# Source numbers of a GNN's gather: odd groups spread over the partitions by TensorE from a resident list, even groups by byte loads

## The edit

The bytes of all odd groups are loaded once, as a list of 124 rows of two groups each, and ScalarE copies them to 16 bits (`SRC_B`). For each odd group one TensorE product, with a column of the identity spread over 128 columns as weights and a row pair's 512 columns as the moving operand, puts the row on all partitions of a PSUM bank; VectorE compares from the bank. The byte load of four groups now takes only its two even groups, 2 x 512 bytes a partition instead of 2048; it stays one DMA. TensorE sends the product for group r+5 ahead of group r. A semaphore of the head is merged into another to make room for the new one; those lines of the diff are left out.

```diff
--- before
+++ after
@@ -31,7 +31,9 @@
 AHEAD = 3
 UR_SLOTS = 8
 HI_BINS, COUNTS, TILE_LIST, TILE_ROWS, ROWS_F, DST_BF = range(1, 7)
+PE_W2T, PE_COUNTS, PE_WU, PE_TILES = range(1, 5)
 SROUNDS = SGROUPS // FR
+BATCHES = SGROUPS // 4
 PAIR_GROUPS = 3
 HUNITS = UNITS // 2
 DGROUPS = 496
@@ -168,6 +170,9 @@
         vec = sb("vec", [F, 8])
         eps = sb("eps", [P, 1])
 
+        banks = ctx.enter_context(nc.psum_tensor("banks", [P, 8, 512], f32))
+        PS = [banks[:, i, :] for i in range(8)]
+
         Gf = G[:, :, :].rearrange("p a b -> p (a b)")
         Zf = Z[:, :, :].rearrange("p a b -> p (a b)")
         Hf = H[:, :, :].rearrange("p a b -> p (a b)")
@@ -202,6 +207,9 @@
         HOT_ODD = [HOT[1], HOT[3]] + [Zf[:, k * 512:(k + 1) * 512].rearrange("p (u e) -> p u e", u=UNIT) for k in (1, 2)]
         UR = MD[:, :, :].rearrange("p k t -> p (k t)")[:, 0:UR_SLOTS * UNIT * F].rearrange("p (k f) -> p k f", k=UR_SLOTS)
         TB = Gf[:, 0:8 * F].rearrange("p (k h f) -> p k h f", k=4, h=2)
+        SRC_U8 = bins[0:BATCHES, 1, 0:2 * UNITS * UNIT // 2].bitcast(u8).rearrange("p (k e) -> p k e", k=2)
+        SRC_B = bins[0:BATCHES, 0, 0:2 * UNITS * UNIT].rearrange("p (k e) -> p k e", k=2)
+        cast_bank = [PS[k] for k in (0, 1, 6, 7)]
         NOROW = Zf[:, 0:UW]
         DRB = S[:, :, :].rearrange("p a b -> p (a b)")[:, 0:TCH * P // 2].bitcast(bf16).rearrange("p (c e) -> p c e", e=P)
 
@@ -258,8 +266,6 @@
         LOADS = 30
 
 
-        banks = ctx.enter_context(nc.psum_tensor("banks", [P, 8, 512], f32))
-        PS = [banks[:, i, :] for i in range(8)]
         seg_bank = [PS[0], PS[1]]
         z_banks = [banks[:, 2:4, :], banks[:, 4:6, :]]
         t0_bank = PS[1:1 + T0_SLOTS]
@@ -303,7 +309,7 @@
         p_xt = sem("p_xt")
         a_ev = sem("a_ev")
         x_ev = sem("x_ev")
-        fold_mm = sem("fold_mm")
+        src_b = sem("src_b")
         fold_ev = sem("fold_ev")
         p_gt = sem("p_gt")
         p_u = sem("p_u")
@@ -543,7 +549,8 @@
             def load_src(p, b, k):
                 sp.wait_ge(e_hot, b * 4 + (listed(p) + 4))
                 sp.nop(nofuse=True)
-                sp.dma_start(OHB[k], src_dram[ds(b * (4 * GROUP_ROWS), 4 * GROUP_ROWS)].partition_broadcast(P)).then_inc(s_row[k], 16)
+                sp.dma_start(OHB[k][:, 0:2 * GROUP_ROWS].rearrange("p (k e) -> p k e", k=2),
+                             src_dram[ds(b * (4 * GROUP_ROWS), 4 * GROUP_ROWS)].rearrange("(k o e) -> k o e", k=2, o=2)[:, 0, :].partition_broadcast(P)).then_inc(s_row[k], 16)
 
             def store_units(p, i, r):
                 sp.wait_ge(e_ev, i * FR + (listed(p) + r + 5))
@@ -566,6 +573,7 @@
 
             sp.wait_ge(s_norow, 16)
             sp.wait_ge(s_src, 16 * (SGROUPS // 4 + 1))
+            sp.dma_start(SRC_U8, src_dram.rearrange("(b k o e) -> b k o e", k=2, o=2, e=GROUP_ROWS)[:, :, 1, :]).then_inc(s_tb, 16)
             for p in (2, 3, 4):
                 sp.wait_ge(x_ready, p)
                 expand_io(p)
@@ -1006,9 +1014,23 @@
                             last = mm(PS[2 + r % 4][own, u * F:(u + 1) * F], HOT[r % 4][:, u, own], TB[:, r % 4, h, :], start=True, stop=True)
                     last.then_inc(e_mm, 1)
 
-                with pe.Fori(0, SROUNDS) as i:
+                def bytes_of(batch, r):
+                    mm(cast_bank[r // 2 % 4][:, 0:GROUP_ROWS], ident_b[0:BATCHES, ds(batch, 1)].to_broadcast([BATCHES, P]), SRC_B[:, r % 4 // 2, :],
+                       start=True, stop=True).then_inc(src_b, 1)
+
+                pe.wait_ge(x_ready, p)
+                pe.wait_ge(src_ev, SGROUPS // 4 + 5)
+                bytes_of(0, 1)
+                bytes_of(0, 3)
+                with pe.Fori(0, SROUNDS - 1) as i:
                     for r in range(FR):
+                        if r % 2 == 0:
+                            bytes_of(i * 4 + (r + 5) // 4, (r + 5) % FR)
                         group(i, r)
+                for r in range(FR):
+                    if r % 2 == 0 and r + 5 < FR:
+                        bytes_of((SROUNDS - 1) * 4 + (r + 5) // 4, r + 5)
+                    group(SROUNDS - 1, r)
 
             def agg_pass(p):
                 with pe.Fori(0, DROUNDS) as i:
@@ -1308,6 +1330,8 @@
                         weigh(DROUNDS - 2, 0)
                     weigh(DROUNDS - 1, None)
 
+            act.wait_ge(s_tb, 48)
+            act_fn(SRC_B, SRC_U8, ACT.Copy).then_inc(src_ev, 1)
             skewed(act, GROUPS, [(squares(X, CHUNKS + GROUPS, GB), 0), (roots(CHUNKS + GROUPS, GB), 1), (normalise(GROUPS), 2)])
             unit_pass(2)
             def conv1_bias(k, par, _):
@@ -1844,10 +1868,14 @@
 
             def unit_pass(p, between=lambda: None):
                 def hot(i, r):
-                    dve.wait_ge(s_row[r // 4], i * 16 + 16 * (PAIRS // 2 + SROUNDS * (p - 2) + 1))
+                    if r % 2:
+                        dve.wait_ge(src_b, i * (FR // 2) + (listed(p) // 2 + r // 2 + 1))
+                        row = cast_bank[r // 2 % 4][:, 0:GROUP_ROWS]
+                    else:
+                        dve.wait_ge(s_row[r // 4], i * 16 + 16 * (PAIRS // 2 + SROUNDS * (p - 2) + 1))
+                        row = OHB[r // 4][:, r % 4 // 2 * GROUP_ROWS:(r % 4 // 2 + 1) * GROUP_ROWS]
                     dve.wait_ge(e_mm, i * FR + (listed(p) + r + 1))
-                    v.tensor_scalar(HOT[r % 4].rearrange("p u e -> p (u e)"), OHB[r // 4][:, (r % 4) * GROUP_ROWS:(r % 4 + 1) * GROUP_ROWS],
-                                    part_f[:, 0:1], None, ALU.is_equal).then_inc(e_hot, 1)
+                    v.tensor_scalar(HOT[r % 4].rearrange("p u e -> p (u e)"), row, part_f[:, 0:1], None, ALU.is_equal).then_inc(e_hot, 1)
 
                 with dve.Fori(0, SROUNDS) as i:
                     for r in range(FR):
```

More of the change, by code:

```diff
@@ L764, in _ @@
             pe.wait_ge(t0_ev, NB // 2 + T0_SLOTS)
-            nc.tensor.transpose(PS[2][0:F, 0:F + 1], W2a[:, :], ident[0:F + 1, 0:F + 1]).then_inc(fold_mm, 1)
+            nc.tensor.transpose(PS[2][0:F, 0:F + 1], W2a[:, :], ident[0:F + 1, 0:F + 1]).then_inc(head_pe, 1)
             pe.wait_ge(head_ready, COUNTS)
@@ L771, in _ @@
             pe.wait_ge(fold_ev, 1)
-            mm(PS[3][0:F + 1, 0:F], W2T[:, :], U1g[:, :], start=True, stop=True).then_inc(fold_mm, 1)
+            mm(PS[3][0:F + 1, 0:F], W2T[:, :], U1g[:, :], start=True, stop=True).then_inc(head_pe, 1)
             pe.wait_ge(head_ready, TILE_LIST)
@@ L1380, in _ @@
             dve.engine_nop().then_inc(head_ready, 1)
-            dve.wait_ge(fold_mm, 1)
+            dve.wait_ge(head_pe, PE_W2T)
             v.tensor_copy(W2T[:, :], PS[2][0:F, 0:F + 1]).then_inc(fold_ev, 1)
@@ L1385, in _ @@
             step(v.memset(one, 1.0))
-            dve.wait_ge(head_pe, 1)
+            dve.wait_ge(head_pe, PE_COUNTS)
             step(v.tensor_copy(c, PS[6][:, 0:BINS]))
@@ L1407, in _ @@
             dve.engine_nop().then_inc(head_ready, 1)
-            dve.wait_ge(fold_mm, 2)
+            dve.wait_ge(head_pe, PE_WU)
             step(v.tensor_copy(WU[:, :], PS[3][0:F + 1, 0:F]))
-            dve.wait_ge(head_pe, 2)
+            dve.wait_ge(head_pe, PE_TILES)
             step(v.tensor_copy(tp_i[:, :], PS[7][0:2 * TCH, 0:P]))
```

## The program it belongs to

```python
def _L1_gnn_ref(X, edge_index, edge_weight):
    messages = edge_weight[:, None] * X[src]
    return jax.ops.segment_sum(messages, dst, num_segments=X.shape[0])

# layer 2 calls this twice
def _gcn_conv(x, W, b, src, dst, norm, n_nodes):
    h = x @ W
    msg = h[src] * norm[:, None]
    return jax.ops.segment_sum(msg, dst, num_segments=n_nodes) + b

# layer 3
msgs = feat[src_idx] * affine[:, None]
agg = jax.ops.segment_sum(msgs, dst_idx, num_segments=feat.shape[0])
out = jnp.concatenate([feat, agg], axis=-1) @ mlp_w.T + mlp_b
# after each layer: x = _layernorm(x + layer(x))
```

## Baseline

| what | value |
|---|---|
| time, median of 3 runs | 9020.38 us (9011.71 to 9029.04) |
| time of the profiled execution | 8984.25 us |
| its span | 8982.5 us |
| granted TensorE clock, mean | 0.737 |
| VectorE compares of the expansion (`TENSOR_SCALAR`) | 1488, 471 to 614 ns each |
| a VectorE operation of layer 0 with an operand in PSUM, 128x384 (L1489) | mean 553 ns |
| ScalarE evictions 128x384 of the expansion | 1488, mean 490 ns |
| stores of the expansion, 192 KB each | 1488, median 4.0 us to landing |
| loads of bytes, 256 KB each | 372, median 4.1 to 4.3 us to landing |

### One profiled run, no edit

How to read it: one execution, slowest core, us unless ns; L and a number is a source line. 1 busy time by engine, 2 the same in 40 slices (tenths; PEclk the granted TensorE clock), 3 DMA queues, 4 the chain that set the end, 5 groups by cost and what they waited for, 6 DMA issues and landing times.

```text
span 8982.5 us, 280463 instructions
## 1 busy us (share of the span) xinstructions
PE 7086.5 (79%) x71517; PEld 5869.0 (65%) x71518; DVE 5794.7 (65%) x20464; ACT 3743.7 (42%) x11486; POOL 6053.4 (67%) x8200
## 2 busy tenths in 40 slices
PE   2788888888557777777778886888888888588887
PEld 2555555555446666666667886777767777577777
DVE  5777777777675555555555666578755688655887
ACT  5555555555342222222224556510045200356996
POOL 2777777777347777777774445777757777677773
PEclk5555555555565555555658898999999999799999
DMA  3455555543412222222225556965659755697555
GB/s 109 141 152 154 152 152 154 152 125 92 44 43 65 66 66 66 66 65 66 66 63 155 158 153 220 307 180 156 145 160 306 216 156 155 132 307 247 155 155 96
DMA packets 862015, 1261.27 MB, mean 140 GB/s; under 512 B 223555, under 2 KB 685597, under 8 KB 861823
## 3 DMA queue, kind: packets, MB, share of 16 engines
q1 hardware_dynamic: 553968, 697.48, 25.3%
q0 software_dynamic: 229664, 550.49, 24.4%
q10 hardware_dynamic: 78320, 12.56, 0.8%
HBM read 762.51 MB, written 497.41 MB: 140 GB/s over the span
## 4 chain that ended last, share of the span: by engine, by line
issue 29%; POOL 15%; PE 15%; DVE 13%; DMA 13%; SPq 7%; DVEq 6%; ACT 1%; POOLq 1%; ACTq 0%
PE banks L973 12%; POOL rows_dram L702 10%; DMA G<-table,idx_st 6%; SPq L551 5%; POOL G L617 4%; DMA units_dram<-MD 3%; DVE AGG L1801 2%; DVE S L1791 2%; DVE X L1801 2%; DVE AGG L1466 2%; DMA BIG<-units_dram,idx_u 2%; DVEq L1450 1%; DVEq L1801 1%; DVEq L1804 1%; SPq L546 1%
## 5 line engine op out<-in xcount | busy, mean ns | idle before, releaser
L702 POOL DMA_INDIRECT rows_dram<-H,idx_st x1664 | 1620.6, 974 | 516.3 <-issue 500.1
L617 POOL DMA_INDIRECT G<-table,idx_st x1664 | 1585.1, 953 | 544.9 <-issue 394.1
L626 POOL DMA_INDIRECT BIG<-units_dram,idx_u x1488 | 1490.7, 1002 | 477.1 <-issue 300.1
L973 PE MATMUL banks<-BIG,S 64*128 64x96 f32 x14880 | 1101.6, 292 | 236.1 <-DVE S L1791 198.2
L973 PEld LDWEIGHTS banks<-BIG,S 64*128 64x128 f32 x14880 | 962.7, 199 | 368.7 <-issue 330.9
L973 PE MATMUL banks<-BIG,CT 64*128 64x96 f32 x14880 | 1078.8, 287 | 107.0 <-DVE CT L1791 64.5
L973 PEld LDWEIGHTS banks<-BIG,CT 64*128 64x128 f32 x14880 | 944.5, 195 | 234.7 <-issue 192.4
L789 PE MATMUL banks<-WE,CT 32*128 32x192 f32 x3328 | 788.0, 595 | 382.8 <-DVE Z L1489 360.3
L1801 DVE TENSOR_TENSOR AGG<-AGG,banks 128x96 f32 x2976 | 749.8, 252 | 327.4 <-PE banks L973 70.3
L1279 ACT ACTIVATE MD<-banks 128x384 f32<-128x384 f32 x1488 | 727.1, 490 | 559.7 <-DMA units_dram<-MD 414.7
L789 PEld LDWEIGHTS banks<-WE,CT 32*128 32x128 f32 x3328 | 420.1, 306 | 697.6 <-DVE Z L1489 662.1
(11 more groups left out here) (310 smaller groups left out, 12423.6 us busy)
## 6 DMA issues: line engine op xcount, KB each, us to landing
units_dram<-MD SPq DMA_DIRECT2D x1488, 192.0 KB, 4.0
rows_dram<-blank SPq DMA_DIRECT2D x166, 600.0 KB
BIG<-rows_dram SPq DMA_DIRECT2D x248, 400.0 KB, 3.6
Z<-src_dram SPq DMA_DIRECT2D x279, 256.0 KB, 4.3
BIG<-dst_dram SPq DMA_DIRECT2D x416, 128.0 KB, 3.1
CT<-in_eaT SPq DMA_DIRECT2D x1664, 16.0 KB
G<-table,idx_st POOLq DMA_INDIRECT x1664
rows_dram<-H,idx_st POOLq DMA_INDIRECT x1664, 2.3
```

Of the source, the lines that this page charges most:

```text
L617: return pool.indirect_dma_start(out=G[:, u, 0:width], out_offset=None, in_=src_table, in_offset=bass.IndirectOffsetOnAxis(ap=idx_st[:, u: ...
L626: pool.indirect_dma_start(out=RD[:, r % DR_SLOTS, :], out_offset=None, in_=units_dram, in_offset=bass.IndirectOffsetOnAxis(ap=idx_u[:, par ...
L702: pool.indirect_dma_start(out=rows_dram, out_offset=bass.IndirectOffsetOnAxis(ap=idx_st[:, u:u + 1], axis=0), in_=MSG[:, u, :], in_offset= ...
L973: last = mm(banks_[h][:, 0:F], hot[own, u, :], rows[own, u * rows.shape[1] // UNIT:u * rows.shape[1] // UNIT + F], start=(u == 0), stop=(u ...
```

## On the chip

Run time went up by 0.80%.

The changed kernel takes 9079.76 us, median of five runs (9077.81 to 9112.38), against 9019.58 us before, median of five: ratio 1.0080, 95% interval [1.0059, 1.0101]. It is slower by 0.8%, clear of the noise; the ratio taken of the time before stands for about 72 us (53 to 91), and the difference of the two medians is 60.

A forecast was written before the change was run, and what follows sets the result against it. The prediction took SyncE's issuing queue to bound the three expansions, with TensorE's products hidden. Possible dearer loads (7 us) and the list (2 us) summed to +2 to +9 us: 9026 us expected, between 8985 and 9062.

The forecast's parts named there:

- The likeliest case of the prediction: Whole kernel: no measurable change, with 9026 us expected.
- SyncE's queue paces the expansions, not the DMA engines: Three expansions: SyncE's issues every 0.65 us set 13.70 us per 16 groups; DMA engines, 0.92 busy, come close behind.
- The strongest case for the other side: Expansions: full DMA engines set the queue's pace; 12% fewer bytes bring 3.42 to 3.16 us, near 8925 us; no chance given.
- The cheaper load leaves the number of issues as it is: Expansions' byte load: still four stores and one load for four groups; possibly 0.02 us more per load, 7 us for 372.
- TensorE's products stay hidden at 3.16 us for four groups: Expansions: two added products, about 0.25 us each with weight load, keep TensorE below the queue's 3.42 us, with little slack.
- The risk that was named: Expansions: TensorE, with its loop and address work, becomes the bound at 3.5 us, some 30 us slower; no chance given.
- VectorE's compare from PSUM: Expansions, two of four groups: a compare may take 0.7 us instead of 0.48, with VectorE busy half of the time.
- The list's load and copy: Loading the list and copying it, paid once: some 2 us added.

## Review

### Why the prediction was wrong

The main cause of the 0.8% is that TensorE became the bound of the three expansions. With the change it needs 14.35 us for the 16 groups of a loop (3.59 for four), where SyncE's queue had set 13.70 (3.42); that is 0.65 us more in each of 93 loops, or about 60 us. The three expansions together grew by 68.6 us, from 1283.0 to 1351.6; the 8 us between the two figures weren't taken apart. With the products left out and all else of the change kept, the expansions took 434 us each instead of 450, together 49 us less; the 20 us that stayed are the dearer issue of the new load, which shows once TensorE is out of the way. The likeliest case of the prediction, no measurable change, didn't come: the ratio is 1.0080 [1.0059, 1.0101].

- **SyncE's queue paces the expansions, not the DMA engines: right.** With fewer bytes and no products the busy share of the DMA engines fell from 0.93 to 0.78, and the queue still took 13.89 us for 16 groups (13.70 before). The strongest case for the other side, that full DMA engines set the queue's pace and fewer bytes bring the kernel to 8925 us, is closed by this.
- **The cheaper load leaves the number of issues as it is: right, with a mis-sized term.** The new load, of half the bytes in two pieces a partition, takes 0.40 us to issue instead of 0.35; 0.05 us in 372 loads are 19 us, where 0.02 and 7 us were held possible. In the changed kernel this is hidden under TensorE; without products it made each expansion 434 us instead of 427.7.
- **TensorE's products stay hidden at 3.16 us for four groups: wrong, and this is the step that failed.** A product was put at 0.25 us: its columns and a little for its weights. It costs 0.46. The columns take 0.21; with products of half the width that was all that a product added. The other 0.25 us is the price of the passage between two widths: the groups' products use weights of 64 columns, by turns for the lower and the upper 64 partitions of a bank, and the list's product uses 128. In the trace the weights of the next group aren't loaded under a full-width product (0.23 us idle), and a product starts only 1.47 us after two groups that take 1.33. Fixing the weights' address changed nothing (450 us). Two full-width products back to back cost 0.67 instead of 0.93, the second only 0.22 of it, and brought the expansions back to 434 us and the kernel to a ratio of 1.0048 [1.0030, 1.0065]. The Trainium skill, "TensorEngine Tiling (Array Packing)", section "Key Properties", says that a change of the tiling mode, and not of the tile alone, drains TensorE; the trace agrees, if the passage from weights of 64 columns to 128 is taken as such a change: there is a gap on both sides of each full-width product (0.14 us ahead, 0.11 behind) and none around the half-width one.
- **The risk that was named came true in another way.** A pace of 3.5 us by loop and address work was held possible, for 30 us. The pace was 3.59, and neither was at fault: with a fixed address it stayed, and over the loop's ends the products keep the same 1.79 us. So the upper end of the range, 9062 us, was too low.
- **VectorE's compare from PSUM: right.** 0.75 us against 0.7 forecast. VectorE was busy for 306 of 452 us, and with all these compares kept and the products left out the expansions ran at 434 us.
- **The list's load and copy: right.** 2.8 us against 2.

The forecast was 6 us over the time before, and the ratio measured stands for 72. Of the 66 us between, the pace that the mis-sized product gave TensorE explains about 60; with the product at the price forecast, the dearer loads would still have cost about 19 of these.

### What to carry to other kernels

Before work goes to an engine that is said to have slack, take that engine's rate from a stretch where it waits for nobody and add the new instruction in the form that it will have. On TensorE, a full-width product between half-width ones is to be costed with the gaps on its two sides, here 0.25 us beside 0.21 us of columns; put such products together. Giving them the width of their neighbours takes the gaps away, but to fill all 128 partitions needs two of them, an estimated 2 x 0.21 = 0.42 us against 0.46, which no run tried. And where the issuing queue is the bound, fewer bytes in a DMA save nothing: this one, of half the bytes in two pieces, even cost more to issue (0.40 us instead of 0.35; no run tells the pieces from the bytes). So even with the products hidden the change won nothing here, and the kernel with products in pairs stayed at 1.0048.

### What the runs showed beside this

The same code took different times in the folds between the expansions. Windows over the fold of the second convolution (the stretch after the second expansion), changed kernel and then half-width products:

```profile
7124.00:7882.00 758.00, 584.59 (x7936) 509.44 (x7936) 592.45 (x1539) 45.88 (x147) 548.34 (x516) 0.91 0.57 132
```

```profile
7077.00:7814.00 737.00, 573.64 (x7936) 497.95 (x7936) 583.77 (x1539) 45.90 (x147) 531.19 (x516) 0.93 0.57 136
```

From the last store of the expansion ahead to the first load of the next this fold took 737, 759, 752, 738, 753 and 753 us in the six profiles (before, after, without products, half width, pairs, fixed address), and the fold ahead of it 750, 749, 751, 762, 750 and 764. In the longer ones of each fold GpSimd is busy for 545 to 551 us (527 to 536 in the shorter ones). The folds' code is the same in all six, and this fold was long without the products too; with one profile of each kernel it can't be told what decides it, and no run here tried. It is enough to move a single run by about 15 us a fold, and is one reason why the stages, and not the spans of two profiles, carry the comparison: of the 122 us between the two spans, 68.6 are the expansions, 22.3 this fold, 28.3 lie ahead of the first expansion (the list's 2.8 among them), 4.2 behind the last one, and the other fold is 1.1 shorter.
